# Tail one-hots made in every pass of a graph kernel, with eight PSUM banks

## The edit

Pass 0 no longer stores the one-hots; passes 1 and 2 load the raw tail numbers (1024 KB a chunk, as the one-hots were, into one buffer) and build the one-hots on VectorE. The build of chunk c+1 stands on VectorE after the third of chunk c's eight selections. All tail phases use eight PSUM banks in place of four.

```diff
@@ -542,20 +540,15 @@
             def tail_phase(p):
                 rb = 16 * TAIL_ROUNDS * p
 
-                def load(c, i, u):
-                    if p == 0:
-                        at_least(sp, t_built, c - 1)
-                        sp.dma_start(tail_raw[u], tl_d[bass.ds(c * CCOLS, CCOLS), :].rearrange("c p -> (c p)")
-                                     .unsqueeze(0).to_broadcast([P, CHW])).then_inc(t_raw_in[u], 16)
-                    else:
-                        sp.wait_ge(t_mm, QG * p + CH * (c - 1))
-                        sp.dma_start(tail_oh[p][u], toht_d[bass.ds(c * P, P), :]).then_inc(t_oh_in[u], 16)
+                def load(c, u):
+
+                    at_least(sp, t_built, CHUNKS * p + c - (1 if p == 0 else 0))
+                    sp.dma_start(tail_raw[p][u if p == 0 else 0],
+                                 tl_d[bass.ds(c * CCOLS, CCOLS), :].rearrange("c p -> (c p)")
+                                 .unsqueeze(0).to_broadcast([P, CHW])).then_inc(t_raw_in[u if p == 0 else 0], 16)
 
                 def store(c, u):
-                    if p == 0:
-                        sp.wait_ge(t_built, c + 1)
-                        sp.dma_start(toht_d[bass.ds(c * P, P), :], tail_oh[0][u]).then_inc(t_oh_out[u], 16)
-                    else:
+                    if p:
                         sp.wait_ge(t_pt, CHUNKS * (p - 1) + c + 1)
                     sp.wait_ge(t_evac, QG * p + CH * (c + 1))
                     sp.dma_start(rows_d[bass.ds(c * CH * P, CH * P), :].rearrange("(g p) w -> p g w", p=P),
...
-                        load(c, i, u)
+                        load(c, u)
                         if not is_int(c, 0):
                             store(c - 1, 1 - u)
                 sp.wait_ge(t_begin, p + 1)
...
                             a.copy(tail_out[p][u][:, n * RW:n * RW + R * W0].rearrange("p (r c) -> p r c", c=W0)[:, :, 0:D],
-                                   banks[n % 4][:, 0:R * width].rearrange("p (r c) -> p r c", c=width)[:, :, 0:D],
+                                   banks[n][:, 0:R * width].rearrange("p (r c) -> p r c", c=width)[:, :, 0:D],
                                    ).then_inc(t_evac, 1)
                 act.wait_ge(t_begin, p + 1)
                 rounds(act, TAIL_ROUNDS, one)
...
                 def built(c, i, u):
-                    dve.wait_ge(t_raw_in[u], 16 * (i + 1))
-                    at_least(dve, t_mm, CH * (c - 1))
-                    at_least(dve, t_oh_out[u], 16 * i)
-                    v.tensor_scalar(tail_oh[0][u], tail_raw[u], iota_col[:], None, ALU.is_equal).then_inc(t_built, 1)
+                    if p == 0:
+                        dve.wait_ge(t_raw_in[u], 16 * (i + 1))
+                    else:
+                        dve.wait_ge(t_raw_in[0], 16 * (TAIL_ROUNDS + CHUNKS * (p - 1) + c + 1))
+                    at_least(dve, t_mm, QG * p + CH * (c - 1) if not first(c, 2) else 0)
+                    v.tensor_scalar(tail_oh[p][u], tail_raw[p][u if p == 0 else 0], iota_col[:], None,
+                                    ALU.is_equal).then_inc(t_built, 1)
 
                 def types(c, u):
                     at_least(dve, t_sel, QG * (p - 1) + CH * (c - 1))
...
                     for n in range(CH):
                         dve.wait_ge(t_evac, QG * p + CH * c + n + 1)
                         v.tensor_tensor(tail_sel[:, n * R * RELS:(n + 1) * R * RELS].rearrange("p (r t) -> p r t", t=RELS),
-                                        banks[n % 4][:, 0:R * XW].rearrange("p (r c) -> p r c", c=XW)[:, :, D:XW],
+                                        banks[n][:, 0:R * XW].rearrange("p (r c) -> p r c", c=XW)[:, :, D:XW],
                                         toh[:, n * R:(n + 1) * R, :], ALU.mult).then_inc(t_sel, 1)
+                        if n == 2 and not is_int(c, CHUNKS - 1):
+                            built(c + 1, i + u, 1 - u)
                     dve.wait_ge(t_sel, QG * (p - 1) + CH * (c + 1))
                     at_least(dve, t_out[u], 16 * (TAIL_ROUNDS * p + i))
                     v.tensor_reduce(tail_out[p][u].rearrange("p (g w) -> p g w", w=RW)[:, :, R * W0:RW],
...
                             select(c, i, u)
+                if p:
+                    built(0, 0, 0)
                 rounds(dve, TAIL_ROUNDS, one)
 
             def head_phase(p):
...
                 dve.wait_ge(t_out[u], 16 * TAIL_ROUNDS)
-                dve.wait_ge(t_oh_out[u], 16 * TAIL_ROUNDS)
             link(v.tensor_copy(head_lo, hrec3[:, :, 1]))
             link(v.tensor_copy(type_h, hrec3[:, :, 2]))
...
-                        if p == 0:
-                            pe.wait_ge(t_built, c + 1)
-                        else:
-                            pe.wait_ge(t_oh_in[u], 16 * (TAIL_ROUNDS * (p - 1) + i + 1))
+                        pe.wait_ge(t_built, CHUNKS * p + c + 1)
                         for n in range(CH):
                             grp = CH * c + n
-                            at_least(pe, t_evac, QG * p + grp - 3)
+                            at_least(pe, t_evac, QG * p + grp - 7 if not is_int(c, 0) else 0)
                             if p:
-                                at_least(pe, t_sel, QG * (p - 1) + grp - 3)
+                                at_least(pe, t_sel, QG * (p - 1) + grp - 7 if not is_int(c, 0) else 0)
                             for r in range(R):
                                 for k in range(3):
-                                    ins = t.matmul(banks[n % 4][:, r * width:(r + 1) * width],
+                                    ins = t.matmul(banks[n][:, r * width:(r + 1) * width],
                                                    tail_oh[p][u][:, (n * R + r) * P:(n * R + r + 1) * P],
                                                    table[:, bass.ds(tiles[n] * (3 * width) + k * width, width)],
                                                    start=k == 0, stop=k == 2)
```

More of the change, by code:

```diff
@@ L92, in build @@
     hl_d = dram("head_lo_rows", (COLS, P), BF16)
-    toht_d = dram("tail_one_hots", (CHUNKS * P, CH * R * P), BF16)
     hoht_d = dram("head_one_hots", (CHUNKS * P, CH * R * P), BF16)
@@ L161, in build @@
         A_TTOH = A_TSEL + CCOLS * RELS
-        A_TEND = A_TTOH + 2 * CCOLS * RELS // 2
+        A_TRAW = A_TTOH + 2 * CCOLS * RELS // 2
+        A_TEND = A_TRAW + CH * R * P // 2
         A_XS0 = A_R
@@ L228, in build @@
         tail_out = [ring(A_TOUT0, 2, CH * RW)] + 2 * [ring(A_TOUT, 2, CH * RW)]
-        tail_raw = ring(A_RAW0, 2, CHW // 2, BF16)
+        tail_raw = [ring(A_RAW0, 2, CHW // 2, BF16)] + 2 * [ring(A_TRAW, 1, CHW // 2, BF16)]
         tail_sel = part(A_TSEL, CCOLS * RELS)
@@ L397, in build @@
         t_built = sem("t_built")
-        t_oh_out = [sem(f"t_oh_out{n}") for n in range(2)]
-        t_oh_in = [sem(f"t_oh_in{n}") for n in range(2)]
         t_mm = sem("t_mm")
```

## What the kernel has to compute

```python
# layer 0 (pass 0 of the kernel): ex = exp(beta * normalised weight - segment max)
out = segment_sum(ex / denom[dst] * xn[src], dst)
# layer 1, two hops (passes 1 and 2)
e   = sum((concat(emb[dst], emb[src]) @ fc_w.T + fc_b) * relation_emb[edge_type], -1)
e   = where(e > 0, e, 0.2 * e)
ex  = exp(e - segment_max(e, dst)[dst])
emb = segment_sum(emb[src] * (ex / segment_sum(ex, dst)[dst])[:, None], dst) + emb
emb = emb / max(norm(emb), eps)
```

## Where the time went without the edit

| | before |
|---|---|
| time, median of 3 runs (lowest to highest) | 17866.44 us (17863.63 to 17875.97) |
| the profiled execution: its own time, its span | 17881.92 us, 17880.2 us |
| busy share of the span: PE, VectorE, ScalarE, GpSimd | 65%, 75%, 51%, 42% |
| mean granted TensorE clock | 0.654 |
| first to last build of one-hots in pass 0 | 5395.5 to 6500.9 us |
| tail phase of pass 2, by its selections | none from 13500 to 13950 us, 385 in the 450 us from 13950, 388 in the next 450, last at 15061.2 us |
| DMA share and rate, 5500 to 6300 us (tail phase, pass 0) | over 90% in each slice, 348 GB/s |
| DMA share and rate, 14000 to 14900 us (tail phase, pass 2) | 50 to 79%, 230 GB/s |

### One profiled run, no edit

How to read it: one execution, slowest core, us unless ns; L and a number is a source line. 1 busy time by engine, 2 the same in 40 slices (tenths; PEclk the granted TensorE clock), 3 DMA queues, 4 the chain that set the end, 5 groups by cost and what they waited for, 6 DMA issues and landing times.

```text
span 17880.2 us, 481184 instructions
## 1 busy us (share of the span) xinstructions
PE 11544.5 (65%) x137166; PEld 9203.6 (51%) x137167; DVE 13475.3 (75%) x45850; ACT 9077.7 (51%) x30201; POOL 7486.8 (42%) x7093
## 2 busy tenths in 40 slices
PE   5976677767765535555553666777776666777775
PEld 3666666666654533333332665555554665555554
DVE  6777777777771118888888677888888667888888
ACT  0077777777763315555553233555555333555554
POOL 0077777777777763333331001333332001333332
PEclk9978877787776665555555787555555787555555
DMA  1000000000009965555554566444444566444444
GB/s 58 0 3 2 2 2 2 2 2 3 2 22 335 348 201 178 170 172 171 172 170 128 174 231 214 144 143 142 143 144 127 181 229 209 144 143 143 143 144 126
DMA packets 1085910, 2267.06 MB, mean 127 GB/s; under 512 B 280643, under 2 KB 683459, under 8 KB 959940
## 3 DMA queue, kind: packets, MB, share of 16 engines
q1 hardware_dynamic: 811716, 1842.86, 31.0%
q0 software_dynamic: 272384, 404.21, 8.4%
HBM read 1442.36 MB, written 804.09 MB: 126 GB/s over the span
## 4 chain that ended last, share of the span: by engine, by line
PE 26%; issue 25%; DVE 23%; POOL 12%; DMA 6%; DVEq 6%; ACT 1%; SPq 1%; POOLq 0%; ACTq 0%
POOL sorted_records L674 6%; PE bank L1836 6%; POOL arena L686 6%; PE bank L1760 5%; DMA arena<-tail_one_hots 5%; PE bank L1641 3%; PE bank L1802 3%; DVE arena L1433 3%; DVE arena L1427 3%; DVEq L1437 3%; DVE arena L1095 2%; DVE type_sum L1359 2%; DVE arena L1416 1%; DVE arena L1368 1%; PE bank L1779 1%
## 5 line engine op out<-in xcount | busy, mean ns | idle before, releaser
L707 POOL DMA_INDIRECT arena<-tail_rows,idx_c x2880 | 3026.5, 1051 | 8035.4 <-PE bank L1836 4411.5
L674 POOL DMA_INDIRECT sorted_records<-arena x3232 | 3459.4, 1070 | 1858.4 <-issue 958.9
L1836 PE MATMUL bank<-arena 128*128 128x65 bf16 x34560 | 2389.0, 243 | 2306.1 <-DVE arena L1433 2272.3
L1836 PEld LDWEIGHTS bank<-arena 128*128 128x128 bf16 x34560 | 1972.3, 129 | 3265.1 <-issue 1273.2
L831 ACT ACTIVATE arena<-arena,expo 128x65 f32<-128x65 f32 x11520 | 3036.1, 334 | 11.7
L1760 PE MATMUL bank<-arena 128*128 x34560 | 2129.3, 233 | 1225.4 <-DMA arena<-tail_one_hots 498.5
L748 ACT ACTIVATE arena<-arena 128x98 bf16<-128x98 bf16 x9696 | 2775.2, 374 | 0.0
L1760 PEld LDWEIGHTS bank<-arena 128*128 128x128 bf16 x34560 | 2026.8, 114 | 1328.2 <-issue 1298.6
L1368 DVE CUSTOM_DVE_ANT_0 arena<-bank,arena 128x512 bf16<-128x512 f32 x2880 | 1987.1, 690 | 477.7 <-PE bank L1802 323.8
L787 ACT COPY arena<-bank 128x256 f32<-128x256 f32 x2880 | 1078.0, 374 | 2275.2 <-PE bank L1760 2266.9
L1802 PE MATMUL bank<-lg_rows,pick 24*128 24x512 bf16 x2880 | 1715.3, 596 | 590.5 <-issue 579.6
(11 more groups left out here) (271 smaller groups left out, 18416.8 us busy)
## 6 DMA issues: line engine op xcount, KB each, us to landing
tail_rows<-arena SPq DMA_DIRECT2D x360, 1056.0 KB
arena<-tail_one_hots SPq DMA_DIRECT2D x240, 1024.0 KB, 7.2
arena<-head_one_hots SPq DMA_DIRECT2D x240, 1024.0 KB, 5.0
arena<-edge_one_hots SPq DMA_DIRECT2D x960, 256.0 KB, 2.7
arena<-tail_lo_rows SPq DMA_DIRECT2D x120, 1024.0 KB
tail_one_hots<-arena SPq DMA_DIRECT2D x120, 1024.0 KB, 10.4
arena<-head_lo_rows SPq DMA_DIRECT2D x120, 1024.0 KB, 6.6
head_one_hots<-arena SPq DMA_DIRECT2D x120, 1024.0 KB, 8.8
```

The source lines that it names most:

```text
L674: g.indirect_dma_start(out=rec_d, out_offset=bass.IndirectOffsetOnAxis(ap=dest8[k][:, s:s + 1], axis=0), in_=rec8[k][:, 4 * s:4 * s + 4], ...
L707: g.indirect_dma_start(out=gin[u * CH + k], out_offset=None, in_=rows_d, in_offset=bass.IndirectOffsetOnAxis(ap=idx_c[u % 2][:, k:k + 1], ...
L1836: ins = t.matmul(banks[5 + n % 2][:, 0:W0], edge_oh[n // 2][:, (n % 2 * R + r) * P:(n % 2 * R + r + 1) * P], cut, start=r == 0 and k == 0, ...
```

## A guess before measuring

The prediction took passes 1 and 2 to be bound by a 14.0 us turn per chunk through the SyncE queue, 556 us more each. 17866 + 1112, with 0 for pass 0, gave about 18980 us, range 18700 to 19130.

## On the chip

Change in run time: +5.6%.

| | before | after |
|---|---|---|
| time, median (lowest to highest) | 17865.03 us (17853.99 to 17875.97), 4 runs | 18872.37 us (18862.83 to 18881.73), 4 runs |
| ratio, 95% interval | | 1.0564 (1.0546 to 1.0582) |
| span of the profiled execution | 17880.2 us | 18872.8 us |
| tail phases of passes 1 and 2, first to last reduction | 1102.2 and 1099.9 us | 1599.9 and 1613.4 us |
| the same, a chunk (119 steps) | 9.25 us | 13.50 us |

The change is slower by 1007 us. The two tail phases of passes 1 and 2 grew by 3213.3 - 2202.1 = 1011.2 us, which is all of the 992.6 us between the spans and a little more. The gathers of pass 0 began 13.7 us earlier and took 11.6 us less, which gives 25.3 us back; some 7 us of the difference aren't accounted for.

The account below looks back on a forecast made before the run.

Parts of the forecast that it names:

- whole turn: Passes 1 and 2: each chunk needs issue, landing, wake-up, build, five selections, reduction and hand-overs in sequence, 14.0 us.
- circle through the SyncE queue: Tail phases of passes 1 and 2 before the change: load behind row store behind reduction, about 19 us carrying two chunks.
- landing of 7.1: Passes 1 and 2: time for the raw load to land after issue, 7.1 us, as its bytes are unchanged.
- five selections 2.1: Passes 1 and 2, VectorE: the chunk's five selections after the build, at 0.42 us each, 2.1 us.
- build 1.3: Passes 1 and 2, VectorE: building the next chunk's one-hots from the raw load, 1.3 us a chunk.
- issue 1.2: Passes 1 and 2, SyncE queue: from the reduction's end to the next load's issue behind the row store, 1.2 us.
- wake-up 0.3: Passes 1 and 2: wake-up, counted between the raw load's landing and the build, 0.3 us a chunk.
- hand-overs 0.2: Passes 1 and 2: hand-overs, counted as the last term of each chunk's turn, 0.2 us.
- The way to the other side: Load lands in 3 us, turn 10 us, gathers give back 200 us: 17850 us; faster by over 0.2% got 0.04.
- PE and the eight banks lie off the turn: Passes 1 and 2: PE starts at the build's end, some 5 us before VectorE asks for its first groups.
- VectorE's own work: Passes 1 and 2: VectorE's work in a chunk, about 8 us, fits within the 14.0 us turn.
- pass 0 gains nothing from the store that it no longer makes: Pass 0: chunks get shorter, but 960 record gathers on GpSimd at issue pace set its end; counted as 0.

## Review

### Why the prediction was right

The forecast was 18980 us in 18700 to 19130; 18872 us were measured. The main cause of the outcome is the one it named: in passes 1 and 2 VectorE waits, in the middle of each chunk's selections, for the raw tail numbers of the next chunk, and the SyncE queue issues that load only behind the row store of the chunk before, which waits for that chunk's reduction. So each chunk takes a whole turn of reduction, issue, landing, build and five selections, 13.50 us against 9.25; over the 238 steps of both passes that is 1011 us, the whole of the loss. Moving only the load ahead of the row store brought 18872 down to 17524 us, below the 17879 us of the kernel before, with 0.0 us of waiting before a build where there had been 6.0 us a chunk. Whether the kernel before would gain from the same order wasn't tried.

- The tail phase before was read as a circle through the SyncE queue that carried two chunks in about 19 us. Right: two chunks took 18.5 us. In both kernels the load of chunk c+1 waits for the reduction of c-1. Before, only PE's matmuls of c+1 needed it, and chunk c went on beside it; now the last five selections and the reduction of chunk c stand behind the build of c+1, so a turn carries one chunk.
- The turn was summed as 14.0 us from a landing of 7.1, five selections 2.1, reduction 1.8, build 1.3, issue 1.2, wake-up 0.3 and hand-overs 0.2. It measured 13.5: landing 7.1, five selections 2.08, reduction 1.83, issue 1.2 (1.0 to 1.4) as counted; the build weighs 1.2, since the selection behind it overlaps its end (10607.55 to 10608.75 us), and wake-up and hand-overs together took under 0.2 where 0.5 was counted. Over 238 chunks these 0.5 us are about the 108 us by which the forecast was high.
- That the landing is on the turn of every chunk was shown by loading a quarter of the bytes: landing 1.9 us less, chunk 1.9 us less, time 437 us less (18435 us). The way to the other side, a load freed of the row store's traffic that lands in 3 us and gathers that give back 200 us, didn't come: the load took 7.1 us behind the store and 5.1 to 5.2 us where no store was beside it, and the last gather started 25 us earlier, 14 of them because the first one did.
- That PE and the eight banks lie off the turn was right for the changed kernel: PE isn't in the chain. Putting four banks back made it 173 us slower (19045 us), so the banks gave something, and the loss isn't theirs. VectorE's own work, counted at about 8 us a chunk, was 7.3.
- That pass 0 gains nothing from the store that it no longer makes was right: its last build came 186 us earlier, but what follows waits for 960 gathers that run at issue pace, the last at 6653.7 us. With the store put back the kernel took 18850 us, where it had taken 18872, and its gathers ran for 1327.7 us against 1326.9: no gain from leaving it out.
- A second raw buffer alone doesn't cure it (18896 us), and another place for the build does so by half: with the build behind the reduction the wait for the load vanished, but PE started late, 11.4 us a chunk, 18390 us.

The Trainium skill, in "DMA: Bandwidth & Descriptors", section "Rules for kernel authors", says to issue a transfer early, compute, and wait for it late. The traces agree: where the load went out right behind a build, 6.0 us before its use, VectorE didn't wait for it, and where it went out behind the reduction, VectorE waited 6.0 us a chunk. The Trainium skill, in "Trainium Kernel Development and Optimization", section "Best Practices", advises double buffers to overlap transfers and compute. The run with a second raw buffer alone shows that this needs the issue to come early too: 18896 us against 18872.

### What to carry to other kernels

A load in a queue like SyncE's here is as late as the wait of whatever stands ahead of it. Before moving the consumer of a load to an earlier place, follow the load back through its queue to what it waits for. If that is the end of the chunk before the one in which the consumer now stands, only one chunk goes through in each turn, and a second buffer doesn't change it. Put loads, whose conditions come early, ahead of stores, whose conditions come late. Bytes and work that are saved in a stage whose end another engine sets (here 126 MB of stores beside 960 gathers) give nothing.

### What the runs showed of the hardware that was not expected

TensorE slows down with the waiting. In the changed kernel's tail phase the granted clock averages 0.75 of full speed, in the kernel before 0.87, and with the load first 0.94. After 5.6 us without a matmul, the chunk at 10609.18 us (a build, then 96 matmuls) starts at half of 2.4 GHz. The granted clock (windows: start and end, us, PE busy us, granted clock, DMA share, GB/s) and ScalarE's copies, one behind each group of 12 matmuls, show it (changed kernel):

```profile
10603.70:10609.00 5.30, 0.00 (x0) 0.95 0.59 213
10609.00:10614.00 5.00, 4.82 (x51) 0.50 0.00 1
...
10616.00:10618.00 2.00, 1.08 (x22) 1.00 1.04 284
```

```profile
10609.18 7.90 PE L1756 MATMUL bank<-arena 128*128 x96 [5.64 <-DVE arena L1218]
10610.60 0.37 ACT L780 COPY arena<-bank 128x256 f32<-128x256 f32 x1 [6.66 <-PE bank L1756]
...
10611.75 0.37 ACT L780 COPY arena<-bank 128x256 f32<-128x256 f32 x1 [0.77 <-PE bank L1756]
...
10615.90 0.37 ACT L780 COPY arena<-bank 128x256 f32<-128x256 f32 x1 [0.36 <-PE bank L1756]
10616.51 0.37 ACT L780 COPY arena<-bank 128x256 f32<-128x256 f32 x1 [0.24 <-PE bank L1756]
```

The first groups are 1.15 us apart, the last 0.61 us. Through most of the idle time the clock still stood high (0.95), and it was low when the matmuls began. It costs nothing where PE is off the chain, as here. In the run with the build last PE was 62% of the chain, the clock was 0.50 from 10304.4 to 10309.0 us and 1.00 from 10310.4 to 10312.2, and four of the seven steps between groups took 1.1 us in place of 0.6, some 2 of its 11.4 us a chunk. With four banks the late group of 12 matmuls took 1.41 us at a clock of 0.50 and 0.93 us at 0.95. The Trainium skill, "TensorE: Matmul & The Clock Gate", Part 1, describes the slow clock as the default that activity lifts. The rows agree: 0.50 when the matmuls began, 1.00 from 10616 us, behind 6.8 us of them.
